# The last layer normalisation's scaling, made by ScalarE as x times r plus a shift

## The chip, the cores and the metric

The kernel runs on one core of one Trainium2 chip. The metric is the device time of one execution in microseconds (us). The kernel before takes 1484.42 us, the median of three runs (1482.53 to 1485.69). TensorE, VectorE, ScalarE, GpSimd and SyncE are PE, DVE, ACT, POOL and SP in the profile.

## The reference

One decoder layer works on x of shape (8, 256, 256), eight batch items of 256 tokens with 256 features. Three sub-layers follow each other, and each is added to its input and normalised per token:

```python
def _layernorm(x, axis=-1, eps=1e-05):
    m = jnp.mean(x, axis=axis, keepdims=True)
    v = jnp.var(x, axis=axis, keepdims=True)
    return (x - m) / jnp.sqrt(v + eps)

x = _layernorm(x + attn(x, ...), axis=-1)        # delta-rule attention, multi-scale convolutions
x = _layernorm(x + xattn(ctx, ctx, x, ...), -1)  # sampled cross attention, 16 heads, 5 samples
x = _layernorm(x + ffn(x, ...), axis=-1)         # 8 experts, top 2, capacity 1536, hidden 1024
```

The change touches only the last of the three normalisations. No learned scale or offset follows it.

## The kernel before, in words

Each engine has its own block of code and its own instruction queue, and semaphores order the engines against each other. The batch items pass through software-pipelined stages (attention, cross attention, routing), whose order is a list written out by hand (ORDER, line 105). The program then turns to the experts one after the other (stage_c on each engine). After each expert GpSimd adds its rows into the table y_rows in HBM by indirect DMAs (add_rows, line 1885), where the second normalisation's result has been stored already. After the last addition the sum x + ffn(x) stands in that table.

What follows is the tail, which the change rewrites. Its data is eight items (B = 8) of two chunks (NC = 2), each chunk 128 tokens on the partitions and 256 features in float32. All its tiles (fx, fbn, fmv, fve, frs, fo) exist once per item, so no buffer is used twice.

SP waits for the last added row (line 546) and issues eight loads of 256 KB, one per item, into fx (line 548). VectorE runs add_norm(i) (line 1702), which waits for the item's load and calls moments (line 1449 and on). That is two BATCH_NORM_STATS2 (line 1455), two BATCH_NORM_AGGREGATE (line 1459) that give the mean and the variance of each chunk, and one TENSOR_SCALAR (line 1461) that adds eps. Each group waits for the one before it through a semaphore (fvar). GpSimd's norm_d(i) (line 1897) waits for these four and raises the two values per partition to the power -0.5 with one TENSOR_TENSOR (line 1775), which counts frs. VectorE's finish(i) (line 1708) waits for frs and computes (x - mean) times r, one TENSOR_SCALAR per chunk (line 1466), into fo, and counts the semaphore fo. The loop at line 1759 makes add_norm one item ahead of finish, so that the power of item i runs while VectorE does the statistics of item i + 1. The last finish stands behind the loop. SP waits for each item's two counts of fo (line 550) and issues its store of 256 KB (line 551), and at last it waits for all eight stores (line 553). ScalarE has nothing to do in the tail; its last instructions are the ReLUs of the last expert. The functions moments, normalize and rsqrt also serve the two earlier normalisations, whose code stays as it is.

Of the kernel before, what the change touches and what calls it, by code (L numbers as in the profile page):

```python
# [22 lines left out]
P = 128  # L23
B, T, D = 8, 256, 256
NC = T // P
# [42 lines left out]
PER = dict(  # L68

    xT_in=16, xTf_in=16, xt_in=16, conv=24, tanh=3, silu=3, sq=2, rinv=2, beta_th=1, beta=2,  # L70
    vb=1, kb=1, x8=2, t1=4, xm=4, taps=98, stat=3, fuse=6, wexp=1, v3=1, osum=2, osq=1, orms=2,
    orr=1, on=1, var1=4, rstd1=1, x1=2,

    ctx_in=16, mask_in=16, length=4, loc=8, parts=5, ixp_in=144, nhat=10, prod=5,
    scr=4, scr_last=1, scs=2, sexp=1, att=3, av=1, av0=1, actx=2, var2=4, rstd2=1, x2=2, rmax=1,
    rexp=1, top=11, ohs=2, count=2, slots=12, res=1, x2_out=16, tags=3,
# [2 lines left out]
    w1_parts=2, w2_hi=1, w2_parts=1, x_hi=3, h_parts=16, w_in0=32, w_in1=32, be_in0=32,  # L79
    be_in1=32, xe_in0=16, xe_in1=16, meta=7, ye=6, y_add=16 * NT,  # L80

    fvar=4, frs=1, fo=2,
)
for j in range(B):
    PER[f"f_in{j}"], PER[f"out_done{j}"] = 16, 16
# [9 lines left out]
    B=(["x1T", "Qc", "off", "tables", "Qt", "first0", "first1"]  # L95
       + [f"{part}{k}{half}" for k in range(NK - 1) for half in range(2)
          for part in ("gather", "dist", "hats")]),
# [32 lines left out]
def at_least(eng, semaphore, value):  # L130

    if not (isinstance(value, int) and value <= 0):
        eng.wait_ge(semaphore, value)


def total(name, i, k):

    return i * PER[name] + k
# [44 lines left out]
def wait_filled(ring, eng, i, use):  # L183
    eng.wait_ge(ring["filled"], i * ring["uses"] + ring["use"][use] + 1)
    return bank_of(ring, use)
# [7 lines left out]
def decoder_layer(nc, x_tok, xT, ctxT, mask, wqkv, wb, convw, msw, kmix, cmix, fw1, fw1s, fb1, fw2,  # L193
# [4 lines left out]
    ALU, ACT, AX = mybir.AluOpType, mybir.ActivationFunctionType, mybir.AxisListType  # L198
# [6 lines left out]
    with ctx:  # L205
        phase1 = ExitStack()

        def keep(name, shape, dt=f32):
            return ctx.enter_context(nc.sbuf_tensor(name, shape, dt))
# [4 lines left out]
        sem = {n: ctx.enter_context(nc.semaphore(n)) for n in PER}  # L214
# [189 lines left out]
        fx = [keep(f"fx{j}", [P, NC, D]) for j in range(B)]  # L404
        fbn = [keep(f"fbn{j}", [P, NC, 6]) for j in range(B)]
        fmv = [keep(f"fmv{j}", [P, NC, 2]) for j in range(B)]
        fve = [keep(f"fve{j}", [P, NC]) for j in range(B)]
        frs = [keep(f"frs{j}", [P, NC]) for j in range(B)]
        fo = [keep(f"fo{j}", [P, NC, D]) for j in range(B)]

        eye = mk[:, M_EYE, :]
# [602 lines left out]
        def _(act):  # L1014
            def read_out(ring, i, use, dst, view, func=ACT.Copy, **kw):
                bank = wait_filled(ring, act, i, use)
                nc.scalar.activation(dst, view(bank), func, **kw).then_inc(was_read(ring, use), 1)  # L1017
# [165 lines left out]
            def split_w2(e, pair, j):  # L1183
                act.wait_ge(sem[f"w_in{j}"], (pair + 1) * PER["w_in0"])
                act.activation(w2_p[0][:, :, :], w2_sb[j][:, :, :], ACT.Copy)\  # L1185
                    .then_inc(sem["w2_hi"], 1)

            def turn_rows(e):
                for n in range(NT // 2):
                    bank = wait_filled(X, act, e, f"xeT{n}")  # L1190
                    act.activation(xeT_p[0][:, :, 2 * n * P:(2 * n + 2) * P], halves(bank),
                                   ACT.Copy).then_inc(sem["x_hi"], 1)

            def stage_c(e, pair, j, more=True):
                act.wait_ge(sem[f"be_in{j}"], (pair + 1) * PER["be_in0"])
                for m in range(HID // P):

                    if m < 2:
                        at_least(act, sem["h_parts"], total("h_parts", e, 0))
                    else:  # L1200
                        act.wait_ge(sem["h_parts"], total("h_parts", e, 2 * (m - 1)))
                    for part, (lo, hi) in (("a", (0, 512)), ("b", (512, CAP))):
                        read_out(C, e, f"h{m}{part}", h_sb[m % 2][:, lo:hi],
                                 lambda b, n=hi - lo: b[:, 0:n], ACT.Relu,
                                 bias=b1_sb[j][:, m:m + 1])
                if more:
                    turn_rows(e + 1)
                    wait_filled(C, act, e, f"y{NT // 2 - 1}")
                    split_w2(e + 1, pair + j, 1 - j)
# [24 lines left out]
                    stage_c(pair * 2 + j, pair, j)  # L1234
            stage_c(E - 2, E // 2 - 1, 0)
            stage_c(E - 1, E // 2 - 1, 1, more=False)


        @block.vector
        def _(dve):  # L1240
            given, batch = {}, {}

            def begin(i, names):
                for name in names:
                    given[name], batch[name] = 0, i

            def end(names):
                for name in names:
                    assert given[name] == PER[name], (name, given[name], PER[name])

            def count_in(ins, name):
                given[name] += 1
                ins.then_inc(sem[name], 1)
# [209 lines left out]
            def normalize(i, src, dst, m, r, rs, done):  # L1463
                dve.wait_ge(sem[rs], total(rs, i, 1))
                for c in range(NC):
                    count_in(dve.tensor_scalar(dst[:, c, :], src[:, c, :], m[:, c, 0:1],
                                             r[:, c:c + 1], ALU.subtract, ALU.mult), done)
# [234 lines left out]
            def add_norm(i):  # L1702
                begin(i, ("fvar",))
                dve.wait_ge(sem[f"f_in{i}"], 16)
                moments(fx[i], fbn[i], fmv[i], fve[i], "fvar")
                end(("fvar",))

            def finish(i):
                begin(i, ("fo",))
                normalize(i, fx[i], fo[i], fmv[i], frs[i], "frs", "fo")  # L1710
                end(("fo",))

            dve.wait_ge(first_in, FIRST)
            dve.wait_ge(zeroed, 2)
            dve.tensor_scalar(convw_sb[:, :, :, :], convw_sb[:, :, :, :], 0.5, None, ALU.mult)\
# [42 lines left out]
            stage_c(E - 1, E // 2 - 1, 1, more=False)  # L1758
            for i in range(B):
                add_norm(i)  # L1760
                if i:
                    finish(i - 1)
            finish(B - 1)


        @block.gpsimd
        def _(pool):
            def rsqrt(dst, src, shape, name):
                n = 1
                for d in shape:  # L1770
                    n *= d
                h = half_m[:, 0:n]
                if len(shape) == 2:
                    h = h.rearrange("p (a b) -> p a b", a=shape[0])
                pool.tensor_tensor(dst, src, h, ALU.pow).then_inc(sem[name], 1)
# [120 lines left out]

            def norm_d(i):
                pool.wait_ge(sem["fvar"], total("fvar", i, 4))
                rsqrt(frs[i][:, :], fve[i][:, :], [2], "frs")

            for n, (ap, value) in enumerate(
                    ((pre[:, :, 0:3], 0.0), (vpad[:, :, 0:PAD], 0.0),
# [31 lines left out]
            for i in range(B):  # L1934
                norm_d(i)
# [77 lines left out]
```

## Time and profile before

| What | us |
|---|---|
| median of three runs | 1484.42 |
| the profiled execution's own time | 1486.53 |
| its span, from first to last instruction | 1484.4 |
| last TensorE matmul of the last expert ends | 1452.9 |
| first load of the tail issued by SP | 1460.45 |
| first statistics of the tail start | 1463.21 |

All positions are us from the start of the span. The span is 2.13 us shorter than the execution's own time. The busy time of an engine over the whole span (VectorE 1109.9 us, GpSimd 394.5 us, ScalarE 741.5 us) says little on the change, which lies in the last 24 us. In that stretch the timeline and the chain of waits are to be read. In a timeline each row is a start, a length, an engine, a line and an operation; the length of a merged row (x2) is from the first one's start to the last one's end.

### The profile page before, as it was taken

Reading aid. Unit: us, or ns where it says so; the run is one execution under the profiler, and the core shown is the slowest. Engines: PE = TensorE matmul, PEld = TensorE weight load, DVE = VectorE, ACT = ScalarE, POOL = GpSimd, SP = SyncE. Lnnn points to the kernel's source line nnn. Section 1 sums busy time; section 2 is a strip of 40 time slices with the busy share of each in tenths; the row PEclk is TensorE's granted clock in tenths of the full one; section 3 lists DMA queues with packets and bytes.
Section 4 is the critical chain, followed back from the end, with each engine's and each line's share of the span. In section 5 each row is a group of like instructions: output and inputs, shape, how many; then the busy total and the mean of one; then the engine's idle time right before and its main releaser. Section 6 shows DMA issues by size and latency. Waiting matters only on the chain.

```text
span 1484.4 us, 24638 instructions
## 1 busy us (share of the span) xinstructions
PE 1179.6 (79%) x8575; PEld 1001.1 (67%) x8582; DVE 1109.9 (75%) x2387; ACT 741.5 (50%) x1193; POOL 394.5 (27%) x303
## 2 busy tenths in 40 slices
PE   4787798689689778967976896897573599999991
PEld 3675677577577566756866775674442599999991
DVE  5988868898998979898897889853525367777754
ACT  1233378368566637855663675576591233333320
POOL 4204005114412501431151134122121122222233
PEclk8799899999899889989998998998675699999996
DMA  8100100000000000000000000001100244444424
GB/s 322 51 1 0 30 1 2 24 15 16 14 18 23 1 26 12 15 21 9 15 8 25 13 15 9 15 23 63 62 14 7 63 104 105 104 103 103 104 26 131
DMA packets 37797, 63.58 MB, mean 43 GB/s; under 512 B 8573, under 2 KB 27494, under 8 KB 34762
## 3 DMA queue, kind: packets, MB, share of 16 engines
q1 hardware_dynamic: 28250, 44.75, 9.1%
q0 software_dynamic: 9456, 17.71, 5.5%
q8 instruction: 45, 0.74, 0.2%
q14 instruction: 46, 0.38, 0.1%
HBM read 39.36 MB, written 22.09 MB: 41 GB/s over the span
## 4 chain that ended last, share of the span: by engine, by line
PE 46%; DVE 32%; issue 10%; ACT 8%; DMA 2%; POOL 1%; SPq 1%; DVEq 1%; ACTq 0%; POOLq 0%
PE bank L559 42%; DVE acc L1319 10%; PE bank L562 4%; ACT nhat L1017 2%; ACT nhat L1132 2%; DVE Tb L1332 2%; DVE actx L1548 1%; DVE Ta L1346 1%; DVE y L1279 1%; DVE XT L1344 1%; DVE Ta L1332 1%; ACT gT L1017 1%; DVE late L1429 1%; DVE o L1424 1%; DVE late L1426 1%
## 5 line engine op out<-in xcount | busy, mean ns | idle before, releaser
L1319 DVE SCALAR_TENSOR_TENSOR acc<-vpad,msw,acc 128x256 f32<-128x256 f32 x736 | 340.1, 525 | 13.3 <-issue 7.2
L1017 ACT ACTIVATE nhat<-bank 120x512 f32<-120x512 f32 x320 | 174.3, 601 | 46.2 <-PE bank L559 45.0
L559 PE MATMUL bank<-ixp,sel 97*120 97x256 bf16 x640 | 113.0, 294 | 56.2 <-ACT nhat L1017 47.5
L1132 ACT ACTIVATE nhat<-nhat 120x2048 f32<-120x2048 f32 x80 | 153.7, 1921 | 4.4
L559 PE MATMUL bank<-w_part,hT_part 128*128 128x256 f32 x1152 | 140.0, 283 | 0.0
L559 PE MATMUL bank<-xeT_part,w_part 128*128 128x512 f32 (+1 forms) x768 | 137.7, 341 | 1.5 <-DVE xeT_part L1647 1.5
L559 PEld LDWEIGHTS bank<-w_part,hT_part 128*128 128x128 f32 x1152 | 138.7, 192 | 0.0
L1891 POOL DMA_INDIRECT y_rows<-ye,yrow_i x48 | 77.3, 1611 | 225.0 <-DVE ye L1697 217.3
L559 PEld LDWEIGHTS bank<-xeT_part,w_part 128*128 128x128 f32 x768 | 120.0, 192 | 18.8 <-issue 1.9
L559 PEld LDWEIGHTS bank<-ixp,sel 97*120 97x120 bf16 x640 | 73.5, 140 | 87.7 <-ACT nhat L1017 66.2
L1841 POOL TENSOR_TENSOR prod<-gs,Qs 128x512 f32<-128x512 f32 x40 | 56.1, 1402 | 235.4 <-ACT gs L1017 222.3
L1017 ACT ACTIVATE W<-bank 128x512 f32<-128x512 f32 x144 | 83.1, 598 | 62.3 <-PE bank L559 45.2
L1017 ACT ACTIVATE h<-bank,b 128x512 f32<-128x512 f32 (+1 forms) x128 | 72.1, 581 | 56.3 <-PE bank L559 46.9
L559 PE MATMUL bank<-nhat,tab 120*32 120x256 f32 x1280 | 94.3, 416 | 3.6 <-ACT gs L1017 2.3
L559 PE MATMUL bank<-Tb,W 128*128 128x128 f32 x384 | 62.1, 329 | 21.8 <-DVE Tb L1332 21.7
L559 PEld LDWEIGHTS bank<-Tb,W 128*128 128x128 f32 x384 | 58.6, 241 | 27.2 <-DVE Tb L1332 26.7
L1185 ACT ACTIVATE w_part<-w 128x2048 fp32r<-128x2048 f32 x8 | 15.3, 1918 | 116.1 <-PE bank L559 116.1
L1781 POOL TENSOR_TENSOR th<-qk 128x512 f32<-128x512 f32 x16 | 18.3, 1141 | 174.8 <-DVE qk L1286 174.8
L1639 DVE TENSOR_TENSOR hT_part<-h,hT_part 128x768 fp32r<-128x768 f32 x64 | 61.3, 958 | 2.2
L1691 DVE TENSOR_TENSOR ye<-bank,b 128x512 f32<-128x512 f32 x24 | 16.6, 692 | 61.2 <-PE bank L559 60.6
L559 PEld LDWEIGHTS bank<-nhat,tab 120*32 120x32 f32 x1280 | 35.5, 115 | 36.8 <-issue 16.8
L1017 ACT ACTIVATE gT<-bank 128x512 f32<-128x512 f32 x80 | 48.1, 602 | 23.8 <-PE bank L559 23.7
(262 smaller groups left out, 2552.5 us busy)
## 6 DMA issues: line engine op xcount, KB each, us to landing
w<-in_w SPq DMA_DIRECT2D x16, 1024.0 KB, 9.2
expert_in<-gs POOLq DMA_DIRECT2D x6, 1056.0 KB, 13.4
xe<-expert_in SPq DMA_DIRECT2D x8, 792.0 KB, 6.3
xT<-in_xT SPq DMA_DIRECT2D x8, 256.0 KB, 2.8
xT_fusion<-in_xT SPq DMA_DIRECT2D x8, 256.0 KB, 2.7
x_tok<-in_x_tok SPq DMA_DIRECT2D x8, 256.0 KB, 2.6
y_rows<-x SPq DMA_DIRECT2D x8, 256.0 KB, 2.6
fx<-y_rows SPq DMA_DIRECT2D x8, 256.0 KB, 4.7
```

The source lines that it names most:

```text
L559: return nc.tensor.matmul(o, lhsT, rhs, start=first, stop=last)
L562: return nc.tensor.transpose(o, a, eye if ident is None else ident)
L1017: nc.scalar.activation(dst, view(bank), func, **kw).then_inc(was_read(ring, use), 1)
L1132: act.activation(nhat[half][:, :, :], nhat[half][:, :, :], ACT.Relu, scale=-1.0, bias=1.0).then_inc(sem["nhat"], 1)
L1185: act.activation(w2_p[0][:, :, :], w2_sb[j][:, :, :], ACT.Copy)\
L1319: ins = dve.scalar_tensor_tensor(dst, src, w, dst, ALU.mult, ALU.add)
L1332: dve.tensor_tensor(dst, bank[:, :].rearrange("p (h t) -> p h t", h=H), in1, op)\
L1639: dve.tensor_tensor(parts[1], x, parts[0].bitcast(f32), ALU.subtract)\
L1691: dve.tensor_tensor(ye[j][:, 2 * n:2 * n + 2, :], bank[:, :].rearrange("p (t d) -> p t d", t=2), b2_sb[j][:, :].unsqueeze(1).broadcast_to( ...
L1781: pool.tensor_tensor(sq[:, t, :, :], qk[:, t, :, :], qk[:, t, :, :], ALU.mult)\
L1841: pool.tensor_tensor(prod[k % 2][:, :, :, :], gs[:, :, k % 2, :, :], split(Qs[:, :, :], XH), ALU.mult).then_inc(sem["prod"], 1)
L1891: pool.indirect_dma_start(out=y_dram, out_offset=bass.IndirectOffsetOnAxis(ap=yrow_i[j][:, t:t + 1], axis=0), in_=ye[j][:, t, :], in_offse ...
```

## The change

VectorE no longer scales: finish is removed, and its loop holds only add_norm. GpSimd computes beside the power a shift of minus mean times r, in two small instructions on 128 partitions by 2 elements. ScalarE, behind its last expert stage, makes fo as Identity(x times r plus shift), one ACTIVATE per chunk, where r and the shift are both read per partition from SBUF. It waits for three counts of frs an item where VectorE waited for one. One small tile per item is new (fshift).

```diff
-    fvar=4, frs=1, fo=2,
+    fvar=4, frs=3, fo=2,
...
+        fshift = [keep(f"fshift{j}", [P, NC]) for j in range(B)]
...
             stage_c(E - 1, E // 2 - 1, 1, more=False)
+            for i in range(B):
+                act.wait_ge(sem["frs"], total("frs", i, PER["frs"]))
+                for c in range(NC):
+                    nc.scalar.activation(fo[i][:, c, :], fx[i][:, c, :], ACT.Identity,
+                                         bias=fshift[i][:, c:c + 1], scale=frs[i][:, c:c + 1])\
+                        .then_inc(sem["fo"], 1)
...
-            def finish(i):
-                begin(i, ("fo",))
-                normalize(i, fx[i], fo[i], fmv[i], frs[i], "frs", "fo")
-                end(("fo",))
...
             for i in range(B):
                 add_norm(i)
-                if i:
-                    finish(i - 1)
-            finish(B - 1)
...
             def norm_d(i):
                 pool.wait_ge(sem["fvar"], total("fvar", i, 4))
+                pool.tensor_scalar(fshift[i][:, :], fmv[i][:, :, 0], -1.0, None, ALU.mult)\
+                    .then_inc(sem["frs"], 1)
                 rsqrt(frs[i][:, :], fve[i][:, :], [2], "frs")
+                pool.wait_ge(sem["frs"], total("frs", i, 2))
+                pool.tensor_tensor(fshift[i][:, :], fshift[i][:, :], frs[i][:, :], ALU.mult)\
+                    .then_inc(sem["frs"], 1)
```

## Rows read from the trace of the kernel before

**Rows 1.** Timeline of the tail: start, length, engine, line, operation, tiles.

```profile
1460.45 3.66 SPq L548 DMA_DIRECT2D fx<-y_rows  x8
1463.21 0.75 DVE L1455 BATCH_NORM_STATS2 fbn<-fx 128x6 f32<-128x256 f32 x2 [8.96 <-DMA fx<-y_rows]
1464.35 0.17 DVE L1461 TENSOR_SCALAR fve<-fmv 128x2 f32<-128x2 f32 x1
1464.56 0.75 DVE L1455 BATCH_NORM_STATS2 fbn<-fx 128x6 f32<-128x256 f32 x2
1464.61 0.72 POOL L1775 TENSOR_TENSOR frs<-fve,minus_half 128x2 f32<-128x2 f32 x1 [6.46 <-DVE fve L1461]
1465.90 0.73 DVE L1466 TENSOR_SCALAR fo<-fx,fmv,frs 128x256 f32<-128x256 f32 x2
1466.66 13.06 SPq L551 DMA_DIRECT2D out<-fo  x8
1467.89 0.73 DVE L1466 TENSOR_SCALAR fo<-fx,fmv,frs 128x256 f32<-128x256 f32 x2
...
1477.62 0.17 DVE L1461 TENSOR_SCALAR fve<-fmv 128x2 f32<-128x2 f32 x1
1477.82 1.54 DVE L1466 TENSOR_SCALAR fo<-fx,fmv,frs 128x256 f32<-128x256 f32 x4
1477.86 0.73 POOL L1775 TENSOR_TENSOR frs<-fve,minus_half 128x2 f32<-128x2 f32 x1 [1.26 <-DVE fve L1461]
```

**Rows 2.** The chain that ended last, by line, from 1463 us on.

```profile
by line: DVE fbn L1455 20.4%; DVE fo L1466 17.0%; DMA fx<-y_rows 11.4%; issue 9.0%; DVE fmv L1459 7.5%; DVE fve L1461 5.2%; POOLq L205 3.2%; POOL frs L1775 3.0%; DVEq L205 1.3%; DVEq L1457 0.6%
```

**Rows 3.** ScalarE's timeline, a pair of Identities, and its last row.

```profile
1037.33 0.84 ACT L1116 ACTIVATE QT<-bank,bq 128x256 f32<-128x256 f32 x2 [2.39 <-PE bank L559]
...
1434.98 1.13 ACT L1017 ACTIVATE h<-bank,b 128x512 f32<-128x512 f32 x2 [0.97 <-PE bank L559]
```

**Rows 4.** Landing times of the loads issued between 1462.9 and 1463.3 us.

```profile
L548 SPq DMA_DIRECT2D fx<-y_rows x2: 432/432/432, 1462.7 to 1463.2; - x2
DMA to landing us min/median/max: 5.0/5.1/5.2
```

**Rows 5.** GpSimd by form: line, operation, tiles, count, busy us, mean ns, idle.

```profile
L1775 POOL TENSOR_TENSOR rinv<-sums,minus_half 128x16 f32<-128x16 f32 x8 | 23.5, 2938 | 0.7
L1775 POOL TENSOR_TENSOR rrms<-rms,minus_half 128x8 f32<-128x8 f32 x8 | 13.2, 1650 | 34.1 <-DVE rms L1434 34.1
L1775 POOL TENSOR_TENSOR rstd<-ve,minus_half 128x2 f32<-128x2 f32 x16 | 11.2, 699 | 182.1 <-DVE ve L1461 182.1
L1796 POOL TENSOR_TENSOR vb<-vt,beta 128x512 f32<-128x512 f32 x8 | 8.3, 1036 | 0.0
L1799 POOL TENSOR_TENSOR kb<-kn,beta 128x256 f32<-128x256 f32 x8 | 5.2, 651 | 0.0
L1907 POOL MEMSET expert<- 128x1 f32 x1 | 0.1, 100 | 0.1
```

**Rows 6.** GpSimd's timeline from 30 to 36 us.

```profile
31.10 0.28 POOL L1788 TENSOR_SCALAR sums<-sums 128x16 f32<-128x16 f32 x1 [5.60 <-issue]
31.46 2.94 POOL L1775 TENSOR_TENSOR rinv<-sums,minus_half 128x16 f32<-128x16 f32 x1
34.37 1.04 POOL L1796 TENSOR_TENSOR vb<-vt,beta 128x512 f32<-128x512 f32 x1
35.37 0.79 POOL L1799 TENSOR_TENSOR kb<-kn,beta 128x256 f32<-128x256 f32 x1
```

**Rows 7.** ScalarE by form, columns as in rows 5.

```profile
L1132 ACT ACTIVATE nhat<-nhat 120x2048 f32<-120x2048 f32 x80 | 153.7, 1921 | 4.4
...
L1042 ACT ACTIVATE th<-y 128x512 f32<-128x512 f32 x24 | 15.2, 634 | 15.1 <-DVE y L1279 15.0
...
L1116 ACT ACTIVATE QT<-bank,bq 128x256 f32<-128x256 f32 x16 | 6.7, 471 | 12.0 <-PE bank L559 12.0
...
L1017 ACT ACTIVATE u<-bank 128x256 f32<-128x256 f32 x16 | 6.2, 385 | 22.2 <-PE bank L559 22.2
```

**Rows 8.** ScalarE by form, its table loads ahead of the Exp.

```profile
L1106 ACT ACT_TABLE_LOAD x8 | 10.3, 1283 | 0.1
```

**Rows 9.** Landing times of the eight stores: min, median, max.

```profile
DMA to landing us min/median/max: 2.0/2.0/3.0
```

**Rows 10.** Busy by stretch: PE, PEld, DVE, ACT, POOL; clock, DMA share, GB/s.

```profile
1474.00:1476.00 2.00, 0.00 (x0) 0.00 (x0) 1.83 (x8) 0.00 (x0) 0.74 (x2) 0.50 0.35 133
```

## The prediction

> **What bounds the kernel now.** The change lies wholly behind the last expert, so I read the timeline of the tail first [rows 1]. The loads of the eight items are issued from 1460.45 us, and VectorE starts when the first has landed, at 1463.21. From there VectorE hardly rests: statistics of one item, then the scaling of the item before. The second item follows the first after 1464.56 - 1463.21 = 1.35 us, because no scaling stands between them; later items come 1467.89 - 1465.90 = 1.99 us apart. The last scaling ends at 1477.82 + 1.54 = 1479.36, and the store issued at its end is the last.
>
> Then I read the chain of waits from 1463 us on [rows 2]. The reader is to see that the tail's chain is VectorE almost alone: statistics (20.4%), scaling (17.0%), aggregates and eps behind them, and the power of GpSimd only once (3.0%), for the last item. So the tail is bound by VectorE at two halves of work an item, and ScalarE, whose last instruction ended at 1434.98 + 1.13 = 1436.11 [rows 3], is idle in it. TensorE has ended too, so its clock does not enter.
>
> **VectorE's part.** The change removes 16 TENSOR_SCALARs from VectorE. What remains of an item is what the first item shows: 1.35 us. Seven steps give the last item's statistics a start of 1463.21 + 7 x 1.35 = 1472.66, and its fve is done 1464.35 + 0.17 - 1463.21 = 1.31 us later, at 1473.97. Before it was 1477.62 + 0.17 = 1477.79. That is 3.82 us earlier.
>
> Does the data come in time? The loads issued sixth and seventh took 5.0 to 5.2 us [rows 4], so they had landed by 1463.2 + 5.2 = 1468.4; VectorE wants the seventh at 1463.21 + 6 x 1.35 = 1471.3. The loads are not late.
>
> **GpSimd's part.** It gets two instructions an item, both on its path: a TENSOR_SCALAR ahead of the power, and a TENSOR_TENSOR behind it that waits for the power's own count. No row has either form at 2 elements.
> - TENSOR_SCALAR: with 16 elements it took 0.28 us [rows 6]. A memset of one element takes 0.10 [rows 5]. I take 0.26; bounds 0.10 and 0.28.
> - Power: 0.73 as now [rows 1].
> - The self-wait: the power of rinv starts 31.46 - 31.10 - 0.28 = 0.08 us after the instruction that it waits for [rows 6]. Between instructions that need not wait there is no gap (vb starts before the power ends) [rows 6], so I take nothing between TENSOR_SCALAR and power.
> - TENSOR_TENSOR: vb at 512 elements takes 1.04 and kb at 256 takes 0.65 [rows 5], which leaves 0.65 - 0.39 = 0.26 for none. I take 0.30. The lowest bound is the 0.10 of a memset, the highest is the 0.73 of the power, as if an instruction of this size cost the same whatever it does. I stay near 0.30 because the power's cost is mostly its own arithmetic: 2938, 1650 and 699 ns for 16, 8 and 2 elements [rows 5] are about 160 ns an element, so 320 of the 699 are elements and the rest is under 0.4.
>
> The sum is 0.26 + 0.73 + 0.08 + 0.30 = 1.37 us an item, all but the same as VectorE's 1.35. So what is next late, after VectorE, is GpSimd, by a hair. The first item's fve ended at 1464.52 and GpSimd began at 1464.61. Eight items give 1464.61 + 8 x 1.37 = 1475.57 for the last shift. (By VectorE's pace alone it would be 1473.97 + 0.09 + 1.37 = 1475.43.)
>
> **ScalarE's part.** Sixteen ACTIVATEs of 128x256 from SBUF with scale and bias both read per partition. From SBUF 512 elements take 0.634 and 2048 take 1.921 [rows 7], or 0.84 ns an element, so 256 elements take 0.42 with constants. A bias per partition costs 471 - 385 = 86 ns [rows 7]; I count the scale alike, and come to 0.59. A pair of Identities of 0.47 each takes 0.84 [rows 3], so the second overlaps the first by 0.10; my pair takes 0.59 + 0.49 = 1.08. Bounds are the 0.84 of that pair and 1.27 for two of 0.634 without overlap. All of these are under 1.35, so ScalarE keeps up, its pairs are hidden under the next item's statistics but for the last, and nothing is queued behind its waits. Identity runs in the stages ahead without a table load of its own: the pair of [rows 3] waited for TensorE's bank alone. Should a table load be put in, it takes 1.28 us [rows 8] once, either in ScalarE's idle time or at the first item; at 1.37 - 1.08 = 0.29 us won back an item, it is gone by the sixth.
>
> **The end.** The last pair ends at 1475.57 + 0.06 + 1.08 = 1476.71, where 0.06 is the wake-up, between the 0.04 from GpSimd's power to the last scaling and the 0.09 from VectorE to GpSimd. Before it was 1479.36. The saving is 2.65 us. The removed 3.82 are paid back by the new instructions on the last item's path: 0.26 + 0.08 + 0.30 on GpSimd, 1.08 for 0.73 on ScalarE, and 0.14 of GpSimd's slower pace. SP's store and its landing (2.0 us) [rows 9] stay: with stores 1.99 apart the DMA engines are busy 0.35 of the time [rows 10], so one store occupies them 0.7 us, and stores 1.37 apart don't queue. From landing to the end of the span nothing changes. No instruction ahead of the tail changes either.
>
> The profiled execution took 1486.53, so it would be 1483.88. That execution lies 2.11 above the median of 1484.42, so for the median I predict 1481.8.
>
> Bounds: with 0.10 for both new instructions and 0.84 for the pair, VectorE's pace decides and the last pair ends at 1473.97 + 0.09 + 1.01 + 0.06 + 0.84 = 1475.97, a saving of 3.39, or 1481.0. With 0.28, 0.73 and 1.27, GpSimd takes 1.82 an item and the end is 1464.61 + 14.56 + 0.06 + 1.27 = 1480.50, a loss of 1.14, or 1485.6.
>
> **The port that VectorE and GpSimd share.** The trace shows the power at 0.73 beside the tail's VectorE work [rows 1] and at 0.699 on average in the earlier stages [rows 5]. The Trainium skill (SBUF — State Buffer, "Who interferes with whom") says that VectorE's TENSOR_SCALAR may take the port pair shared with GpSimd for its whole length, while an instruction with one SBUF input outside those modes never does. By that rule the change takes away the only such instructions of size in the tail. The power could fall to 0.70 and GpSimd's item to 1.34, VectorE's pace would decide, and the last shift would come at 1473.97 + 0.09 + 1.34 = 1475.40: a saving of 2.8 us in place of 2.65.
>
> **Rivals.**
> First, GpSimd is the clear bound at about 1.55 us an item, because TENSOR_TENSOR and the waits cost more than my fit. For it: the wake-up from fve to the power takes 0.09 us [rows 1], which my sum leaves out of GpSimd's pace, and kb, 0.65 on average, has taken 0.79 once [rows 5, 6]. Against it: nothing in the rows has a wait longer than 0.09. The end is 1464.61 + 12.40 + 1.14 = 1478.15, a saving of 1.2: 1483.2.
>
> Second, the other side: a two-element instruction of GpSimd costs as much as the power. Both new ones take 0.73, an item takes 2.27, and the end is 1464.61 + 18.16 + 1.14 = 1483.91, or 4.55 later: 1489.0. It decides from the point where an item costs more than (1479.36 - 1.14 - 1464.61) / 8 = 1.70, so where the two new instructions together cost 0.89 rather than 0.56. Against it: TENSOR_SCALAR's 0.28 at 16 elements.
>
> Third, contention: each of GpSimd's three instructions waits half of a statistics instruction (0.2 us of 0.4) [rows 1], as they all start at an arbitrary point in VectorE's work. An item takes 1.37 + 0.6 = 1.97 and the end is 1481.51, 2.15 later: 1486.6. Against it: the power started at 1464.61, in the middle of statistics, and took 0.72 [rows 1].
>
> Fourth, the earlier last store does not shorten the run, as something else sets the end: 1484.4. The chain [rows 2] shows nothing of the kind.
>
> **How the numbers follow.** About 0.2%, or 3.0 us, is what a measurement can tell from no change. Forecast 0.79, first rival 0.12, second 0.03, third 0.03, fourth 0.03. The forecast lies 0.3 us inside the bound of 3.0. The runs of before spread over 3.2 us, so a measured median may fall on either side: of its 0.79 I give 0.36 to faster, 0.42 to no change and 0.01 to slower by run noise. The first and fourth rivals are no change (0.15), the second is slower (0.03), of the third 0.02 is no change and 0.01 slower. That is faster 0.36, same 0.59, slower 0.05. The range takes the best bound with 1.4 of run noise below it, 1479.6, and above reaches over the first rival with the same noise, 1484.6.
>
> **What would show it.** In the profile after, VectorE's statistics should start 1.35 us apart and its fve of the last item end at 1474.0 if the tail starts at 1463.2; GpSimd's groups should show about 0.26 and 0.30 us for the new forms, with its powers 1.35 to 1.40 apart; ScalarE's ACTIVATEs 0.59 each; the last store should be issued 13.5 us after the first statistics, where it was 16.2. Powers over 1.70 apart would make the prediction wrong in sign, and over 1.5 in size. A last store 2.6 us earlier without a shorter span would speak for the fourth rival.

## The result

The changed kernel takes 1478.95 us, median of 20 runs (1475.83 to 1482.83), where the kernel before, in 20 runs, takes 1482.49. The ratio is 0.9977 with a 95% interval of 0.9966 to 0.9988: 3.4 us faster, between 1.8 and 5.0. Two later timings on other occasions gave 0.9984 (0.9972 to 0.9996) and 0.9971 (0.9958 to 0.9985).

The predicted time of 1481.8 and its range from 1479.6 missed the 1478.95. The median of three runs from which it starts, 1484.42, lies 1.93 above that of the 20 runs. That is most of the 2.85 us; nearly all of the rest stands in the trace, a gain of 3.43 where 2.65 was forecast.

The timeline of the changed kernel's tail (the first item, and the last two; columns as in [rows 1]):

```profile
1458.46 3.66 SPq L549 DMA_DIRECT2D fx<-y_rows  x8
1461.22 0.75 DVE L1462 BATCH_NORM_STATS2 fbn<-fx 128x6 f32<-128x256 f32 x2 [8.70 <-DMA fx<-y_rows]
1462.36 0.17 DVE L1468 TENSOR_SCALAR fve<-fmv 128x2 f32<-128x2 f32 x1
1462.56 0.75 DVE L1462 BATCH_NORM_STATS2 fbn<-fx 128x6 f32<-128x256 f32 x2
1462.62 0.24 POOL L1898 TENSOR_SCALAR fshift<-fmv 128x2 f32<-128x2 f32 x1 [6.20 <-DVE fve L1468]
1462.83 0.72 POOL L1774 TENSOR_TENSOR frs<-fve,minus_half 128x2 f32<-128x2 f32 x1
1463.63 0.19 POOL L1902 TENSOR_TENSOR fshift<-fshift,frs 128x2 f32<-128x2 f32 x1
1463.86 1.09 ACT L1241 ACTIVATE fo<-fx,fshift,frs 128x256 f32<-128x256 f32 x2 [29.48 <-POOL fshift L1902]
...
1470.66 0.22 POOL L1898 TENSOR_SCALAR fshift<-fmv 128x2 f32<-128x2 f32 x1 [0.17 <-DVE fve L1468]
1471.75 0.17 DVE L1468 TENSOR_SCALAR fve<-fmv 128x2 f32<-128x2 f32 x1
1472.00 0.22 POOL L1898 TENSOR_SCALAR fshift<-fmv 128x2 f32<-128x2 f32 x1 [0.18 <-DVE fve L1468]
1472.97 0.20 POOL L1902 TENSOR_TENSOR fshift<-fshift,frs 128x2 f32<-128x2 f32 x1
1473.20 1.09 ACT L1241 ACTIVATE fo<-fx,fshift,frs 128x256 f32<-128x256 f32 x2 [0.25 <-POOL fshift L1902]
```

Where [rows 1] has items 1.99 us apart, these are 1.34 apart (1472.00 - 1470.66). GpSimd waits 0.17 us for VectorE at each item, and so it is VectorE's pace alone that counts. The last scaling ends at 1473.20 + 1.09 = 1474.29, which is 13.07 us behind the first statistics; before it was 1479.36 - 1463.21 = 16.15. That is 3.08 us less. But from the first statistics to the end of the span it is 1479.0 - 1461.2 = 17.8 in place of 1484.4 - 1463.2 = 21.2, which is 3.4 us less. Some 0.35 us are gained behind the last scaling, where I had said that nothing changes.

They are found where the program's block closes (line 205). There each engine's queue has a DRAIN, the instruction with which it closes its part, and the engines then wait for each other at a barrier of semaphores. The view of that one line, of the kernel before: duration min/median/max in ns, first and last start in us.

```profile
L205 POOLq EVENT_SEMAPHORE  x2: 17/17/17, 1484.2 to 1484.3; - x2
L205 POOLq DRAIN  x1: 6375/6375/6375, 1477.8 to 1477.8; - x1
L205 SPq DRAIN  x1: 13/13/13, 1481.7 to 1481.7; - x1
L205 SPq EVENT_SEMAPHORE  x1: 17/17/17, 1484.4 to 1484.4; - x1
```

The same of the changed kernel:

```profile
L205 POOLq EVENT_SEMAPHORE  x2: 17/17/17, 1478.8 to 1478.9; - x2
L205 POOLq DRAIN  x1: 5840/5840/5840, 1472.9 to 1472.9; - x1
L205 SPq DRAIN  x1: 13/13/13, 1476.6 to 1476.6; - x1
L205 SPq EVENT_SEMAPHORE  x1: 17/17/17, 1478.9 to 1478.9; - x1
```

SP has waited for all stores and is done at 1481.7 before, and at 1476.6 after. It then waits for over 2 us, and GpSimd's DRAIN ends only at 1477.8 + 6.4 = 1484.2, and at 1472.9 + 5.8 = 1478.8. The span ends just behind it. The DRAINs of VectorE and ScalarE in this stretch were over by 1479.4 and by 1474.3. So the stores had 2.5 us to spare before and 2.2 after, and what set the end was GpSimd's last instruction (the runs f1_delay and f2_nopool below test this): it ended at 1477.86 + 0.73 = 1478.59 [rows 1], and the span at 1484.43, 5.84 later; after the change it ended at 1472.97 + 0.20 = 1473.17, and the span at 1479.01, again 5.84 later. Counted from the first statistics, GpSimd's last instruction moved from 15.38 to 11.95 us: 3.43 earlier, which is the whole difference.

### The profile page after: what moved, and what is told of

It is laid out like the page before. It is cut to its first block, busy times and chain, and to the rows that moved or that the text cites. A ratio compares the mean times of both kernels' runs of the same rounds, so it can differ in the third digit from the quotient of the medians.

```text
span 1479.0 us, 24661 instructions
## 1 busy us (share of the span) xinstructions
PE 1181.8 (80%) x8582; PEld 1002.2 (68%) x8582; DVE 1103.3 (75%) x2371; ACT 749.4 (51%) x1209; POOL 397.2 (27%) x319
## 4 chain that ended last, share of the span: by engine, by line
PE 47%; DVE 31%; issue 10%; ACT 8%; DMA 2%; SPq 1%; POOL 1%; DVEq 1%; ACTq 0%; POOLq 0%
PE bank L560 43%; DVE acc L1326 10%; PE bank L563 4%; ACT nhat L1018 2%; ACT nhat L1133 2%; DVE Tb L1339 2%; DVE Ta L1353 1%; DVE actx L1555 1%; DVE XT L1351 1%; DVE y L1286 1%; DVE Ta L1339 1%; ACT gT L1018 1%; DVE late L1436 1%; SPq L470 1%; DVE o L1431 1%
## 5 line engine op out<-in xcount | busy, mean ns | idle before, releaser
L1186 ACT ACTIVATE w_part<-w 128x2048 fp32r<-128x2048 f32 x8 | 15.3, 1918 | 116.2 <-PE bank L560 116.2
L560 PE MATMUL bank<-xT,wqkv 128*128 128x256 f32 x192 | 54.4, 434 | 7.2 <-DMA xT<-in_xT 5.8
```

Of the source, the lines that this page charges most:

```text
L560: return nc.tensor.matmul(o, lhsT, rhs, start=first, stop=last)
```

## The experiments

S below is the start of the first statistics. It falls between 1456.1 and 1464.2 us in the profiles of kernels whose program ahead of the tail is the same, so these are compared by what lies behind S. Where no ratio is given, the kernel ran once, under the profiler.

**e1_tile.** Did the body move with the new tiles?

```diff
         frs = [keep(f"frs{j}", [P, NC]) for j in range(B)]
+        fshift = [keep(f"fshift{j}", [P, NC]) for j in range(B)]
```

> The kernel before with the eight small fshift tiles added, nothing else: the tiles behind them lie 64 bytes further in SBUF. Theory (the whole gain lies in the tail, the body of the program is untouched): ratio 1.000 to the kernel before, the tail from the first statistics to the end of the last scaling stays 16.15 us. Rival (the body moved too, which is why the profiled run of the changed kernel began its tail 2.0 us earlier): ratio near 0.9990, the first statistics start at about 1461 us and not at 1463.

The ratio is 0.9998 (0.9987 to 1.0009), and the tail keeps its 16.15 us. S was 1461.12, as early as in the changed kernel, as the rival had it, and the interval takes in the rival's 0.9990, so this run alone does not decide. But the changed kernel, run again as e2_after, has the same tiles and S at 1464.23, later than the kernel before. So S varies from run to run by more than the 2 us between the two profiled runs, which need no effect of the tiles.

**e2_after, g2_after.** The changed kernel again.

> The changed kernel again, beside the others on one chip. Theory: the last scaling ends 13.07 us after the first statistics, against 16.15 before, which is 3.1 us or a ratio of 0.9979. Rival (the body gains too): a ratio of 0.9970 or less on the same chip as e1_tile.

> The changed kernel again on the same chip. Theory (the run ends with GpSimd's DRAIN, 3.41 us earlier than before): ratio 0.9977. Rival (only the last scaling's 3.08 us, or less, count): 0.9979 or more; told apart by the traces, not by this ratio, which is the reference for g1_best.

0.9984 and 0.9971, with tails of 13.09 and 13.16 us and spans of 17.80 and 17.88 behind S. The three timings of this program lie on both sides of 0.9977, which is what 3.4 us of 1482 make. The rival of a gain in the body asked for 0.9970 or less on e1_tile's chip and did not get it.

**e3_pool4, e4_pool1.** Which pace counts?

```diff
                     .then_inc(sem["frs"], 1)
+                for k in range(3, 3 + 4):          # e4_pool1: 3 + 1
+                    pool.wait_ge(sem["frs"], total("frs", i, k))
+                    pool.tensor_tensor(fspare[i][:, :], fshift[i][:, :], frs[i][:, :], ALU.mult)\
+                        .then_inc(sem["frs"], 1)
```

> The changed kernel with four more small multiplications an item on GpSimd, each waiting for the one before, into a spare tile; ScalarE waits for all of them. Theory (two paces, the slower one sets the tail): each costs 0.195 + 0.08 us, GpSimd's item becomes 1.17 + 4 x 0.275 = 2.27 us, more than VectorE's 1.34, and the last scaling ends 1.40 + 8 x 2.27 + 0.04 + 1.09 = 20.7 us after the first statistics, which makes the kernel slower than before by 4.5 us, ratio 1.0030. Rival (only the last item's chain counts, whatever GpSimd's pace): 13.07 + 1.10 = 14.2 us, still faster than before by 2.

> The changed kernel with one more small multiplication an item on GpSimd, waiting for the one before. Theory (the slower of two paces sets the tail): GpSimd's item becomes 1.17 + 0.275 = 1.44 us, just over VectorE's 1.34, so the last scaling ends 1.40 + 8 x 1.44 + 0.04 + 1.09 = 14.1 us after the first statistics. Rival (VectorE's pace sets it still, the multiplication counts once): 13.07 + 0.28 = 13.35.

The timeline of e3_pool4, its last item:

```profile
1476.79 0.22 POOL L1899 TENSOR_SCALAR fshift<-fmv 128x2 f32<-128x2 f32 x1
1476.85 1.09 ACT L1242 ACTIVATE fo<-fx,fshift,frs 128x256 f32<-128x256 f32 x2 [1.14 <-POOL fspare L1907]
1476.96 0.72 POOL L1775 TENSOR_TENSOR frs<-fve,minus_half 128x2 f32<-128x2 f32 x1
1477.76 0.20 POOL L1903 TENSOR_TENSOR fshift<-fshift,frs 128x2 f32<-128x2 f32 x1
1478.03 1.02 POOL L1907 TENSOR_TENSOR fspare<-fshift,frs 128x2 f32<-128x2 f32 x4
1479.09 1.09 ACT L1242 ACTIVATE fo<-fx,fshift,frs 128x256 f32<-128x256 f32 x2 [1.14 <-POOL fspare L1907]
```

GpSimd no longer waits for VectorE (no bracket behind its rows), an item takes 2.24 us (1479.09 - 1476.85), and the last scaling ends at S + 20.48, against 20.7 expected and 14.2 of the rival. The ratio, 1.0026 (1.0016 to 1.0036), answers to 25.19 us behind S, 4.0 more than before. With one addition the powers were 1.40 apart and the last scaling ended at S + 13.85 (14.1 expected, 13.35 of the rival). So the slower of two paces sets the tail. Without additions GpSimd's item comes to 2.24 - 1.10 = 1.14 us, under VectorE's 1.34.

**e5_dveshift.** Who should make the shift?

```diff
+            def shift(i):
+                dve.wait_ge(sem["frs"], i + 1)
+                dve.scalar_tensor_tensor(fshift[i][:, :], fmv[i][:, :, 0], -1.0, frs[i][:, :],
+                                         ALU.mult, ALU.mult).then_inc(sem["fsh"], 1)
```

> ScalarE scales as in the changed kernel, but VectorE makes the shift with one SCALAR_TENSOR_TENSOR of 128x2, one item behind its statistics; GpSimd has only the power. Theory (VectorE's pace sets the tail): 0.20 us more an item, 1.54 in place of 1.34 from the second on, the last scaling ends about 14.0 us after the first statistics: slower than the changed kernel by 1.0, faster than before by 2.1. Rival (GpSimd's two added instructions on the last path are what costs): about 12.9, as the last path loses 0.18 + 0.24 and gains 0.2.

Items are 1.41 us apart, not 1.54, and the last scaling ends at S + 13.43: between the two expectations. The shift costs VectorE 0.07 an item and not 0.20: it takes 0.16, but the next statistics, which need not wait for it, start 0.08 behind its start. The span behind S is 17.73 us, no longer than the changed kernel's 17.78, although the last scaling is 0.36 later. A rule by the last store can't explain that; GpSimd's last instruction, now a power without a multiplication behind it, ends at S + 11.89.

**e6_poolonly.** GpSimd's part of the change alone.

```diff
# the kernel before, with fshift and these two instructions on GpSimd, read by nobody
+                pool.tensor_scalar(fshift[i][:, :], fmv[i][:, :, 0], -1.0, None, ALU.mult)\
                 rsqrt(frs[i][:, :], fve[i][:, :], [2], "frs")
+                pool.tensor_tensor(fshift[i][:, :], fshift[i][:, :], frs[i][:, :], ALU.mult)\
```

> One part of the change alone: the kernel before, VectorE scales, and GpSimd makes the shift beside its power although nobody reads it. Theory: VectorE's pace of 1.99 us covers GpSimd's 1.17, only the last power comes later by the TENSOR_SCALAR ahead of it, 0.18 us, and the last scaling ends 16.33 us after the first statistics. Rival (GpSimd's small instructions hold up VectorE's at a shared port): statistics or scaling get longer than 0.42 and 0.41, the pace is over 2.1 us and the tail over 17 us.

The timeline at its end:

```profile
1471.62 0.22 POOL L1900 TENSOR_SCALAR fshift<-fmv 128x2 f32<-128x2 f32 x1 [0.78 <-DVE fve L1462]
1471.80 0.76 POOL L1776 TENSOR_TENSOR frs<-fve,minus_half 128x2 f32<-128x2 f32 x1
1472.33 1.35 SPq L552 DMA_DIRECT2D out<-fo  x2
1472.59 0.73 DVE L1467 TENSOR_SCALAR fo<-fx,fmv,frs 128x256 f32<-128x256 f32 x2 [0.28 <-POOL frs L1776]
1472.63 0.19 POOL L1904 TENSOR_TENSOR fshift<-fshift,frs 128x2 f32<-128x2 f32 x1
```

The last scaling ends at S + 16.36, as expected, VectorE's pace stays at 1.99, and its scalings take 407 ns on average where they took 409: GpSimd does not hold VectorE up at a port. The other way round there is a small effect. The power takes 0.70 us on average in e5_dveshift, where VectorE scales nothing, and 0.73 in the kernel before; with a TENSOR_SCALAR just ahead of it, it takes 0.72 in the changed kernel and 0.75 here. So VectorE's scaling beside it goes with 0.03 us more. But the span behind S grows from 21.2 to 21.7, by 0.5 and not by 0.2. The multiplication, for which nobody waits, delays the end. Its end, 1472.82, and the span's, 1478.66, are 5.84 apart. From here on the new theory is that GpSimd's last instruction sets the end.

**e7_lastdve, f4_skip.** Shortening the last item's path. In f4_skip GpSimd also leaves the shift of that item out.

```diff
-            for i in range(B):
+            for i in range(B - 1):
                 act.wait_ge(sem["frs"], total("frs", i, PER["frs"]))
...
+            finish(B - 1)        # VectorE, waits for the power alone
```

> The changed kernel, but VectorE, which has nothing left to do, scales the last item as before, waiting for the power alone. Theory (behind the last statistics the chain power, shift, pair of ACTIVATEs is in series): the last scaling ends at the power's end + 0.04 + 0.78, 12.5 us after the first statistics, 0.57 less. Rival (the last store, not the scaling, sets the end): the span behind the first statistics stays as in the changed kernel, 17.8 us.

> VectorE scales the last item, as in e7_lastdve, and GpSimd makes no shift for it, only the power. New theory: GpSimd's last instruction ends 0.18 + 0.08 + 0.20 = 0.46 us earlier, so the span behind the first statistics is 17.3 us (plus what VectorE may wait for a load, as in e7_lastdve), and it ends 5.84 us after the power. Rival (the last store sets the end): the last scaling ends 0.76 us earlier than in the changed kernel and the span behind the statistics is 17.0.

In e7_lastdve the last scaling ended at S + 13.09, and the span behind S was 18.38 us: neither expectation. The timeline shows why, at its third item:

```profile
1459.36 0.75 DVE L1462 BATCH_NORM_STATS2 fbn<-fx 128x6 f32<-128x256 f32 x2
...
1461.28 0.75 DVE L1462 BATCH_NORM_STATS2 fbn<-fx 128x6 f32<-128x256 f32 x2 [0.62 <-DMA fx<-y_rows]
```

VectorE had to wait 0.6 us for the third load. Without that it would be 12.5 and 17.8, an estimate from 13.09 and 18.38 less 0.58, the delay of its start: the scaling gained its 0.57, the span nothing. In f4_skip no load was late; the last scaling ended at S + 12.31 and the span at 17.32. The new theory had said 17.3, the rule by the last store 17.0.

**e8_ahead.** VectorE's pace cut down.

```diff
-                add_norm(i)
+                if i + 1 < B:
+                    stats(i + 1)
+                means(i)             # aggregates and eps of item i, wait for its statistics
```

> The changed kernel, but VectorE does the statistics of item i + 1 ahead of the aggregates of item i, so that the wait between them costs nothing. Theory: VectorE's item falls from 1.34 to 1.23 us and then GpSimd, at 1.17 + up to 0.1 of wake-up, is as slow, so the last scaling ends 12.9 us after the first statistics, only 0.2 less. Rival (VectorE's pace alone): 7 x 0.11 = 0.77 less, 12.3 us.

The last scaling ended at S + 13.00, near the 12.9 expected, though by other amounts. VectorE's item fell to 1.00 us, not 1.23, GpSimd's powers were 1.13 apart, and the third item's statistics waited 0.83 us for its load:

```profile
1464.37 0.75 DVE L1712 BATCH_NORM_STATS2 fbn<-fx 128x6 f32<-128x256 f32 x2 [0.83 <-DMA fx<-y_rows]
```

So a faster VectorE has two things close behind it: GpSimd's 1.13 and the third load.

**f1_delay, f2_nopool.** The new theory by itself: work added on GpSimd behind everything, and GpSimd without any work in the tail.

```diff
# f1_delay
             for i in range(B):
                 norm_d(i)
+            pool.memset(idle[:, :], 0.0).then_inc(sem["idle"], 1)
# f2_nopool: no norm_d at all; VectorE and ScalarE in its place
+                dve.reciprocal(finv[i][:, :], fve[i][:, :]).then_inc(sem["finv"], 1)
+                act.activation(frs[i][:, :], finv[i][:, :], ACT.Sqrt).then_inc(sem["own"], 1)
+                dve.scalar_tensor_tensor(fshift[i][:, :], fmv[i][:, :, 0], -1.0, frs[i][:, :],
```

> The changed kernel with one memset of 128x2112 (1.86 us where the kernel has another) on GpSimd behind its last shift, into a tile that nobody reads. New theory (the span ends 5.84 us after GpSimd's last instruction, because its DRAIN is the last to reach the closing barrier, not with the last store): the span behind the first statistics grows from 17.78 to 19.6 us, with the last scaling still at 13.07. Rival (the last store and what follows it set the end): 17.78 stays, as SyncE needs nothing of the memset.

> GpSimd has nothing to do in the tail: VectorE adds a reciprocal of var + eps and the shift, ScalarE a Sqrt of 128x2 ahead of its pairs (its table loaded in idle time). VectorE's item is then about 1.75 us, ScalarE's pair and root 1.3. New theory: GpSimd's DRAIN ends long before, SyncE is the last at the barrier, and the span ends 2.6 us after the last scaling where it was 4.7 to 5.4 so far. Rival (4.7 us behind the last scaling are fixed): 4.7 again.

The closing of f1_delay, columns as above:

```profile
L205 POOLq DRAIN  x1: 7632/7632/7632, 1467.8 to 1467.8; - x1
L205 SPq DRAIN  x1: 13/13/13, 1471.4 to 1471.4; - x1
L205 SPq EVENT_SEMAPHORE  x1: 17/17/17, 1475.6 to 1475.6; - x1
```

And of f2_nopool:

```profile
L206 POOLq DRAIN  x1: 8783/8783/8783, 1452.0 to 1452.0; - x1
L206 SPq DRAIN  x1: 13/13/13, 1476.7 to 1476.7; - x1
L206 SPq EVENT_SEMAPHORE  x1: 17/17/17, 1476.8 to 1476.8; - x1
```

With the memset SP is done at 1471.4 as in the changed kernel (S + 15.3), and waits until 1475.6: the span behind S is 19.6 us, as the theory said. Without work on GpSimd its DRAIN is over at 1460.8, and SP waits for nobody. From the last scaling to the end of the span it is now 2.5 us in place of 4.7 (2.6 expected, 4.7 of the rival). The tail is 17.0 us, shorter than the changed kernel's, though its last scaling comes at S + 14.51, 1.44 later.

**f3_best, g1_best.** Both findings used: statistics one item ahead, GpSimd for the items 0 to 4, then VectorE's reciprocal and shift with ScalarE's Sqrt, the last item scaled by VectorE.

```diff
+FROM = 5
...
-            for i in range(B):
+            for i in range(FROM):
                 norm_d(i)
...
+                    stats(i + 1)
+                means(i)
+                if i >= FROM:
+                    inverse_var(i)
+                if i > FROM:
+                    own_shift(i - 1)
+            finish(B - 1)
```

> What the two theories point to: statistics one item ahead, GpSimd serves the items 0 to 4 alone, items 5 to 7 take VectorE's reciprocal and ScalarE's Sqrt, VectorE scales the last item itself. Theory: GpSimd's last instruction ends 8.4 us after the first statistics, its DRAIN 5.84 later, at 14.3; the last scaling ends at 11.6 and SyncE is done at 14.0: a span of about 14.4 behind the first statistics in place of 17.78 in the changed kernel and 21.19 before, 6.8 us less than before, ratio 0.9954. Rival (the closing is fixed at 4.7 behind the last scaling): 16.3 us and 0.9967.

> The kernel of f3_best again, beside the changed kernel on one chip. The traces say 14.85 us behind the first statistics against 17.78 for the changed kernel and 21.19 before. Theory (the body is the same in all three, so the tails' difference is the gain): ratio 1 - 6.34 / 1482 = 0.9957 to before, 0.0020 below the changed kernel's. Rival (some of it is lost outside the tail, as the 0.9973 of its first timing hints): a ratio no lower than the changed kernel's.

The closing of f3_best:

```profile
L206 POOLq DRAIN  x1: 5842/5842/5842, 1469.3 to 1469.3; - x1
L206 SPq DRAIN  x1: 13/13/13, 1476.1 to 1476.1; - x1
```

GpSimd is through at 1475.2, and SP at 1476.1 is the last. The spans behind S are 14.88 and 15.06 us, 6.3 and 6.2 less than before and 2.9 and 2.8 less than with the change. 14.4 was expected for f3_best. A wait of 0.5 us for the third load is in its tail, but the last scaling still ended at S + 11.68, near the 11.6 expected. Most of the difference arose behind it: the last two stores were issued only 0.37 us apart, the last one landed after 2.3 us in place of 2.0, and SP was done 3.0 us behind the last scaling, where in the changed kernel it was 2.3. The ratios to the kernel before are 0.9973 (0.9959 to 0.9987) and 0.9964 (0.9948 to 0.9981), so the version beats the kernel before. The 0.9954 expected of f3_best lies outside its interval, which is nearer to the rival's 0.9967; the interval of g1_best takes in its expected 0.9957. Why the first timing gave less than its trace is not shown. The changed kernel beside it got 0.9971; the medians, 1476.08 and 1478.87, are 2.8 us apart, but the intervals overlap. The 2.8 to 2.9 us over the changed kernel are shown by the traces, not settled by the times.

## Why the prediction was right and wrong

- VectorE's part was right: 1.35 us an item said, 1.34 seen, and the last eps done at S + 10.70 as against 10.76 worked out, 3.88 us earlier than before for the 3.82 of the sum.
- GpSimd's part was too dear. The TENSOR_SCALAR was sized at 0.26 and shows 0.22, of which the power covers the end; the TENSOR_TENSOR was sized at 0.30 and shows 0.20. An item came to 1.37 us in the sum and is 1.14. So "GpSimd is next late, by a hair" was false, and the 0.14 us for its pace did not arise. The Trainium skill (Perfetto Trace Analysis, "GPSIMD Engine Instruction") says to time GpSimd by the spacing of starts and not by reported lengths. The trace agrees: the power starts 0.18 us behind an instruction that reports 0.22. My sum used lengths.
- ScalarE's part was right: 0.592 each and 1.09 the pair, for 0.59 and 1.08. The Trainium skill (ScalarE: Activation LUTs, "What ACT_TABLE_LOAD costs") gives 186 ns and 0.833 an element, and 93 for each operand per partition; an estimate from it is 585 ns, and the trace agrees. No table load came.
- These sizes make 0.43 of the 0.78 us by which the gain was undersized (3.08 for 2.65 at the last scaling).
- "From landing to the end of the span nothing changes" was the step that failed in kind, as f1_delay and f2_nopool showed. The end hung on GpSimd's last instruction, not on the last store. Its path had a different gain, 3.43 us: VectorE's 3.88 less the 0.45 that the new instructions add on GpSimd, without ScalarE's slower pair. That gives the other 0.35. The fourth rival had half of it (something else sets the end), was put at 0.03 and was thought to bring no gain, since I took the closing for fixed. I had written that the chain of [rows 2] shows nothing of the kind, and misread it. It holds POOLq L205 with 3.2%, GpSimd's queue at the closing line, and its shares add up to 78.6%: it ends with the last scaling at 1479.36, 5.1 us ahead of the span's end, and says nothing of those 5.1 us. The one power in it is the seventh item's, at 1475.88, and not the last one's. SP's wait at the block's end stands in the waits of SP's queue in the kernel before (who waited for whom: us in total, times, longest); it is put down to PE's queue, but PE had long ended, and so it had to be another:

```profile
SPq L205 <- PEq L205: 2.7, 1, 2.7
```

It had no place in my sum.
- The other rivals fell. GpSimd at 1.55, 1.97 or 2.27 us did not come about; in e6_poolonly neither engine waited for the length of the other's instruction. But the point from which GpSimd's cost decides is real, as e3_pool4 showed.
- The paragraph on the shared port came to VectorE's pace and a gain of 2.8 us, because the power would get 0.03 shorter. VectorE's pace did decide, but the power stood at 0.72; the new instructions were what was shorter than in the sum.
- The best bound, a saving of 3.39, lies beside the measured 3.43 by luck: of its terms, neither the 0.10 for each new instruction nor the 0.84 for the pair was met.
- "The loads are not late" was argued from the seventh load, the wrong one. The tight one is the third: VectorE wants it at S + 2.68. In the profiles of the changed kernel and its relatives it was late by up to 0.6 us, and by 0.8 with the statistics ahead.
- The range failed mainly on its starting point: a median of three runs of a kernel whose 20 runs go from 1475.06 to 1485.69. I gave 1.4 us to that noise, and the median alone was off by 1.9.

## What to carry to other kernels

Before one counts a shorter last store as a gain, look at who reaches the closing barrier last; an engine off the path of the data can set it, and work that nobody reads can delay it. When one of two engines in lock step is relieved, work out the pace of each in starts, not in lengths, and look which load the faster pace will meet first. An absolute forecast is no better than the runs that its base rests on.

## What the runs showed of the hardware

GpSimd's closing DRAIN ended 5.6 us after its last instruction in each profile where GpSimd worked in the tail, and the span 5.84 after it wherever GpSimd was last at the barrier, with a power, a multiplication or a memset as the last instruction; with an indirect DMA as the last (f2_nopool) the DRAIN was over 1460.8 - 1455.1 = 5.7 us behind it. What GpSimd's DRAIN does in this time no run shows. SP's DRAIN took 0.013 us. On 128x2, a GpSimd TENSOR_SCALAR took 0.22 us, a TENSOR_TENSOR multiplication 0.20 and a power 0.70 to 0.75. The loads of the tail, issued 0.4 to 0.5 us apart, land unevenly: the third took from 3.6 to 4.9 us in different runs.
